# A two-layer megakernel: expert pairs at six per five steps from step 98, V and the first shared chunk before the first score

### What does this kernel compute?

```python
xn = layernorm(x)
x = x + ssm(xn) + ffn0(xn)                      # layer 0
xn = layernorm(x)
# layer 1: attention, B=2, N=1024, 16 heads of 8
energy = einsum('bhqd,bhkd->bhqk', q, k) + bias[None]
att = softmax(energy / (sqrt(C) * temp))
out = einsum('bhqk,bhkd->bhqd', att, v) -> (B, N, C) @ Wp + bp
# layer 1: 64 experts, top 8 of each token, plus the shared MLP
rw = route(xn, gate_w, gate_bias)               # 8 weights per token
expert_out = vmap(lambda g, u, d: silu(x @ g.T) * (x @ u.T) @ d.T)(Wg, Wu, Wd)
routed = einsum('eth,te->th', expert_out, rw)
shared = silu(x @ Sg.T) * (x @ Su.T) @ Sd.T
x = x + out + routed + shared
```

### Which lines change?

The pairs go from steps 88 to 183, one a step, to steps 98 to 177, six in five steps. The V projection and the gate and up of the first shared chunk stand before the first score on TensorE, with V in banks 2 and 3, and the shared MLP is eight steps earlier. ScalarE issues only the first set of stacked K rows; the others go by SyncE's queue, the third set in steps 37 and 53. Corner loads are issued early, the first weights of the experts at step 69. Rows of the pairs are loaded from GpSimd's queue, with six buffers instead of eight, and returned rows have six buffer sets instead of four. The additions start at step 182 + 23/4 instead of 188 + 13/2 and follow one another more closely.

```diff
--- before.py
+++ after.py
@@ -66,14 +66,14 @@
 E1, I1, TOPK, GROUPS, TOPG = 64, 88, 8, 8, 4
 MT = TOK * TOPK // P + E1
 PAIRS = MT // 2
-YBUFS = 4
+YBUFS = 6
 LAG = 28
 BLOCKS = HEADS * QT * 2
 STEPS = BLOCKS + LAG
-PAIRS_FROM, PAIR_STEPS = 88, 96
+PAIRS_FROM, PAIR_STEPS = 98, 80
 PAIRS_TO = PAIRS_FROM + PAIR_STEPS
-XBUFS, WBUFS, CORNERS = 8, 5, 4
-SHARED_AT = 6
+XBUFS, WBUFS, CORNERS = 6, 5, 4
+SHARED_AT = -2
 WCOLS = 2 * I1 + DIM
 
 
@@ -113,8 +113,8 @@
 def routed_step(n):
 
     t, k = divmod(n, TOPK)
-    step = PAIRS_TO + 4 + 13 * (t + 1) // 2 + 4 * k // 5
-    return step if step <= BLOCKS else BLOCKS + 3 * (step - BLOCKS) // 2
+    step = PAIRS_TO + 4 + 23 * (t + 1) // 4 + 2 * k // 3
+    return step if step <= BLOCKS else BLOCKS + 8 * (step - BLOCKS) // 5
 
 
 SLOTS = MT + 8
@@ -266,7 +266,7 @@
         flipped = sb("flipped", [P, P], BF16)
 
         PW = 2 * P
-        m_x = act_flat.rearrange("p (b i d) -> p b i d", b=XBUFS, i=2)
+        m_x = act_flat[:, 0:XBUFS * 2 * P].rearrange("p (b i d) -> p b i d", b=XBUFS, i=2)
         m_y = xsT[:, LEN:2 * LEN].rearrange("p (b a d) -> p b a d", b=4, a=2)
         m_xT = [w[:, :, :].rearrange("p a n -> p (a n)") for w in (w_dn, w_out)]
         m_th = zeros[:, :].rearrange("p (b n) -> p b n", b=2)
@@ -442,6 +442,10 @@
                     sp.dma_start(d_y0[(j - 3) * P:(j - 2) * P], y0[(j - 3) % 2]).then_inc(y0_out[(j - 3) % 2], 16)
                 before = now
 
+            sp.wait_ge(run_out, 16)
+            for n in range(2):
+                for side in range(2):
+                    load_corner(sp, side, n)
             sp.wait_ge(read, READS * (WINDOWS - FIRST_KEPT))
             sp.wait_ge(u_ready, WINDOWS)
             for dst, name in ((w_gate1, "w_gate1"), (w_q, "w_q"), (w_k, "w_k"), (minus, "minus"), (gbias, "gbias"), (w_v, "w_v"),
@@ -458,14 +462,9 @@
             sp.wait_ge(fills, 32)
             sp.wait_ge(parts_out[0], 16 * PARTS)
             stack_rows(sp, 0, 0)
-            sp.wait_ge(run_out, 16)
-            load_corner(sp, 0, 0)
             sp.wait_ge(stacked[0], 16 * STACKS)
             stack_rows(sp, 1, 0)
-            load_corner(sp, 0, 1)
-            for n in range(2):
-                load_corner(sp, 1, n)
-            stack_rows(sp, 2, 0)
+            stack_rows(sp, 1, 1)
 
             def expert(j):
                 return bass.ds(sp.value_load(etab[0:1, j:j + 1], min_val=0, max_val=E1 - 1), 1)
@@ -477,12 +476,6 @@
                 for a in range(2):
                     sp.dma_start(m_w[:, p % WBUFS, a, :], A["w_1"][expert(2 * p + a)].rearrange("a p n -> p (a n)")).then_inc(mw_in[p % WBUFS], 16)
 
-            def load_rows(p):
-
-                if p >= XBUFS:
-                    sp.wait_ge(mxT_psum, p - XBUFS + 1)
-                sp.dma_start(m_x[:, p % XBUFS, :, :], d_xs[p * PW:(p + 1) * PW].rearrange("(p i) d -> p i d", i=2)).then_inc(mx_in[p % XBUFS], 16)
-
             def maxima_rows(n):
 
                 sp.wait_ge(nmT_ready, n + 1)
@@ -495,9 +488,6 @@
                     sp.dma_start(Qs[HALF * b + MAXROW:HALF * b + KROWS, n * LEN:(n + 1) * LEN].rearrange("k (q n) -> k q n", q=QT),
                                  d_nm[n, QT * b:QT * (b + 1)].rearrange("q k n -> k q n")).then_inc(nm_in[n % 2], 16)
 
-            sp.wait_ge(etab_ready, 1)
-            for p in range(WBUFS):
-                load_weights(p)
             for step in range(STEPS):
                 block = step - LAG
                 if step % 16 == 2 and 0 < step // 16 <= HEADS:
@@ -507,14 +497,13 @@
                 if step == 6:
                     sp.wait_ge(unit_psum, UNIT["scores", 3, 1] + 1)
                     load_corner(sp, 0, 2)
-                if step == PAIRS_FROM:
-                    sp.wait_ge(scattered, 16 * TILES * TOPK)
-                    sp.wait_ge(sdn_psum, CHUNKS)
-                    for p in range(XBUFS + 2):
-                        load_rows(p)
+                if step in (37, 53):
+                    stack_rows(sp, 2, (37, 53).index(step))
+                if step == 69:
+                    sp.wait_ge(etab_ready, 1)
+                    for p in range(WBUFS):
+                        load_weights(p)
                 for p in pairs_of(step):
-                    if p + XBUFS + 2 < PAIRS:
-                        load_rows(p + XBUFS + 2)
                     if p + WBUFS < PAIRS:
                         load_weights(p + WBUFS)
             for k in range(4):
@@ -594,7 +583,19 @@
                     pool.wait_ge(y_used, t - YBUFS + 1)
                 pool.indirect_dma_start(ybuf[t % YBUFS][k], None, d_ys, bass.IndirectOffsetOnAxis(ap=slots[:, t, k:k + 1], axis=0)).then_inc(y_in[t % YBUFS], 16)
 
+            def load_rows(p):
+
+                if p >= XBUFS:
+                    pool.wait_ge(mxT_psum, p - XBUFS + 1)
+                pool.dma_start(m_x[:, p % XBUFS, :, :], d_xs[p * PW:(p + 1) * PW].rearrange("(p i) d -> p i d", i=2)).then_inc(mx_in[p % XBUFS], 16)
+
+            pool.wait_ge(scattered, 16 * TILES * TOPK)
+            pool.wait_ge(sdn_psum, CHUNKS)
+            for p in range(XBUFS + 2):
+                load_rows(p)
             for p in range(PAIRS):
+                if p + XBUFS + 2 < PAIRS:
+                    load_rows(p + XBUFS + 2)
                 pool.wait_ge(my_ready, p + 1)
                 pool.dma_start(d_ys[p * PW:(p + 1) * PW].rearrange("(a p) d -> p a d", a=2), m_y[:, p % 4, :, :]).then_inc(my_out[p % 4], 16)
             for k in range(4):
@@ -709,11 +710,10 @@
             sc.wait_ge(fills, 32)
             sc.wait_ge(parts_out[1], 16 * PARTS)
             sc.wait_ge(bp_added, 1)
-            for n in range(len(HEAD_SETS)):
-                stack_rows(sc, n, 1)
+            stack_rows(sc, 0, 1)
             for g in range(TILES // TB):
                 sc.wait_ge(v_psum, g + 1)
-                sc.activation(V[:, TB * g:TB * g + TB, :, 0:HD], bank[6 + g % 2].rearrange("p (t h d) -> p t h d", t=TB, h=HEADS), ACT.Copy).then_inc(v_copied, 1)
+                sc.activation(V[:, TB * g:TB * g + TB, :, 0:HD], bank[2 + g % 2].rearrange("p (t h d) -> p t h d", t=TB, h=HEADS), ACT.Copy).then_inc(v_copied, 1)
             for c in range(CHUNKS):
                 for m in range(2):
                     sc.wait_ge(sgu_psum, 2 * c + m + 1)
@@ -962,11 +962,33 @@
             last.then_inc(etab_psum, 1)
 
 
+            def values(g):
+
+                if g >= 2:
+                    pe.wait_ge(v_copied, g - 1)
+                for q in range(TB):
+                    t = g * TB + q
+                    last = pe.matmul(bank[2 + g % 2][:, q * P:(q + 1) * P], xn1T[:, t * P:(t + 1) * P], w_v, start=True, stop=True)
+                last.then_inc(v_psum, 1)
+
+            def shared_gate_up(c, m):
+
+                if c:
+                    pe.wait_ge(sact_ready, 2 * c + m - 1)
+                pe.matmul(bank[m][0:I1, :], w_sh[:, m * I1:(m + 1) * I1], xn1T[:, c * CHUNK:(c + 1) * CHUNK], start=True, stop=True)
+                pe.matmul(bank[6 + m][0:I1, :], w_sh[:, (2 + m) * I1:(3 + m) * I1], xn1T[:, c * CHUNK:(c + 1) * CHUNK],
+                          start=True, stop=True).then_inc(sgu_psum, 1)
+
             pe.wait_ge(part_ready, 2 * CHUNKS * PARTS)
+            for g in range(TILES // TB):
+                values(g)
+            pe.wait_ge(etab_ready, 1)
+            pe.wait_ge(slots_ready, 1)
+            shared_gate_up(0, 0)
+            shared_gate_up(0, 1)
+            pe.wait_ge(v_copied, TILES // TB)
             pe.wait_ge(stacked[0], 16 * STACKS)
             pe.wait_ge(run_in, 32)
-            pe.wait_ge(etab_ready, 1)
-            pe.wait_ge(slots_ready, 1)
 
 
             def unit_bank(u):
@@ -1047,25 +1069,6 @@
                     last = pe.transpose(out[:, q * P:(q + 1) * P], OT[:, q * P:(q + 1) * P], ident[:, :])
                 last.then_inc(unit_psum, 1)
 
-            def values(g):
-
-                if g >= 2:
-                    pe.wait_ge(v_copied, g - 1)
-                for q in range(TB):
-                    t = g * TB + q
-                    last = pe.matmul(bank[6 + g % 2][:, q * P:(q + 1) * P], xn1T[:, t * P:(t + 1) * P], w_v, start=True, stop=True)
-                last.then_inc(v_psum, 1)
-
-            def shared_gate_up(c, m):
-
-                if c == 0:
-                    pe.wait_ge(v_copied, TILES // TB)
-                else:
-                    pe.wait_ge(sact_ready, 2 * c + m - 1)
-                pe.matmul(bank[m][0:I1, :], w_sh[:, m * I1:(m + 1) * I1], xn1T[:, c * CHUNK:(c + 1) * CHUNK], start=True, stop=True)
-                pe.matmul(bank[6 + m][0:I1, :], w_sh[:, (2 + m) * I1:(3 + m) * I1], xn1T[:, c * CHUNK:(c + 1) * CHUNK],
-                          start=True, stop=True).then_inc(sgu_psum, 1)
-
             def shared_down(c, half):
 
                 if half == 0:
@@ -1137,8 +1140,6 @@
                     maxima_turned(step // 16 - 1)
                 if block % 16 == 4 and block > 16:
                     products_turned(block // 16 - 1)
```

(3 more changed lines are left out.)

### What does the profiler show before the change?

The page is one execution under the profiler, slowest core; times in us unless marked ns, Lnnn a source line. Parts: engine busy times, 40 slices in busy tenths (PEclk is TensorE's granted clock), DMA queues, the critical chain, the costliest instruction groups (busy, mean ns, idle before and its releaser), DMA issues.

```text
span 1171.2 us, 18949 instructions
## 1 busy us (share of the span) xinstructions
PE 942.8 (80%) x5806; PEld 574.5 (49%) x5806; DVE 948.5 (81%) x1993; ACT 705.3 (60%) x1316; POOL 397.9 (34%) x409
## 2 busy tenths in 40 slices
PE   0835389999999887578777799999999998777794
PEld 0513278888888774243122255566565663112222
DVE  7389999999999947756688899877676777998954
ACT  0587877888888404211466666666676676555582
POOL 0239400000000501177776312222222224777663
PEclk9967689999999998878699999999999999998988
DMA  8800012112110110398223366667767753333212
GB/s 291 298 19 16 9 43 71 55 57 71 55 56 28 36 29 36 122 181 198 51 75 61 71 178 173 186 185 187 203 189 197 187 171 75 67 67 65 50 47 62
DMA packets 104237, 123.49 MB, mean 105 GB/s; under 512 B 17427, under 2 KB 81899, under 8 KB 104107
## 3 DMA queue, kind: packets, MB, share of 16 engines
q1 hardware_dynamic: 77685, 82.15, 24.1%
q0 software_dynamic: 13824, 31.48, 8.8%
q10 hardware_dynamic: 12630, 8.65, 7.1%
HBM read 79.49 MB, written 43.13 MB: 105 GB/s over the span
## 4 chain that ended last, share of the span: by engine, by line
PE 51%; DVE 34%; ACT 7%; issue 5%; ACTq 2%; DMA 1%; SPq 0%; DVEq 0%
DVE arena L1272 11%; PE psum L1033 9%; DVE nmh L1444 8%; PE psum L1101 6%; PE psum L864 6%; ACT arena L653 5%; DVE arena L1275 5%; PE psum L989 5%; PE psum L1112 4%; PE psum L1014 4%; PE psum L1090 2%; DVE resid L1509 2%; ACTq L373 2%; PE psum L930 2%; PE psum L1022 2%
## 5 line engine op out<-in xcount | busy, mean ns | idle before, releaser
L1444 DVE TENSOR_REDUCE nmh<-psum 128x1 f32<-128x512 f32 x512 | 332.0, 686 | 99.8 <-PE psum L989 87.4
L653 ACT ACTIVATE arena<-arena,ABC 128x256 f32<-128x256 f32 x608 | 254.5, 496 | 47.3 <-PE psum L864 24.2
L864 PE MATMUL psum<-arena 128*128 128x256 f32 x1024 | 230.5, 384 | 16.3 <-DVE arena L1275 9.2
L864 PEld LDWEIGHTS psum<-arena 128*128 128x128 f32 x1024 | 194.9, 193 | 45.2 <-DVE arena L1275 13.6
L1272 DVE SCALAR_TENSOR_TENSOR arena<-arena,decay 128x512 f32<-128x512 f32 x302 | 212.9, 747 | 2.8 <-ACT arena L653 2.4
L989 PE MATMUL psum<-arena 51*128 51x512 bf16 x512 | 104.0, 400 | 70.0 <-DVE nmh L1444 56.0
L599 POOL DMA_DIRECT2D d_ys<-xsT x96 | 68.4, 713 | 252.8 <-ACT xsT L749 248.6
L584 POOL DMA_INDIRECT d_xs<-xsT,slots x128 | 124.6, 973 | 79.4 <-issue 79.4
L595 POOL DMA_INDIRECT arena<-d_ys,slots x128 | 122.8, 959 | 51.6 <-issue 37.2
L1275 DVE TENSOR_SCALAR arena<-arena 128x512 f32<-128x512 f32 x304 | 115.6, 424 | 0.0
L1014 PE MATMUL psum<-arena 51*128 51x512 bf16 x512 | 104.0, 403 | 4.8 <-ACT up L728 2.1
(11 more groups left out here) (246 smaller groups left out, 1436.3 us busy)
## 6 DMA issues: line engine op xcount, KB each, us to landing
arena<-in_w SPq DMA_DIRECT2D x192, 152.0 KB, 3.1
d_xs<-zeros SPq DMA_DIRECT2D x50, 256.0 KB, 2.1
arena<-d_xs SPq DMA_DIRECT2D x96, 128.0 KB, 3.0
d_ys<-xsT POOLq DMA_DIRECT2D x96, 128.0 KB, 3.2
corner_p<-d_runs ACTq DMA_DIRECT2D x27, 192.0 KB, 6.2
w_gu<-in_w_gu SPq DMA_DIRECT2D x13, 256.0 KB, 2.7
up<-in_w_gu SPq DMA_DIRECT2D x12, 256.0 KB, 2.7
d_parts<-arena SPq DMA_DIRECT2D x6, 512.0 KB, 2.8
```

The lines of the kernel that those rows point to most:

```text
L653: last = sc.activation(of_state(w, c), both_ways(w, h), ACT.Copy, scale=ABC[:, 1, c:c + 1])
L864: last = pe.matmul(bank[5 + v % 2][:, 2 * h * P:2 * (h + 1) * P], diagC[:, c, :], of_state(w, c), start=(c == 0), stop=(c == CH - 1))
L1444: dve.tensor_reduce(nmh[:, n % 2, b * QT + q, a:a + 1], bank[(2, 3, 5)[u % 3]].rearrange("p (a n) -> p a n", a=1), X, ALU.max, negate=True ...
```

### How long did it take before?

| | before |
|---|---|
| time, median of 3 runs | 1170.57 us (1170.0 to 1171.96) |
| the profiled execution's own time | 1172.98 us |
| its span | 1171.2 us |
| mean granted TensorE clock | 0.929 of full speed |
| TensorE busy | 942.8 us (80%) |
| VectorE busy | 948.5 us (81%) |
| ScalarE busy | 705.3 us (60%) |
| GpSimd busy | 397.9 us (34%) |
| maxima, L1444 on VectorE, 512 of them | mean 686 ns |
| additions of returned rows, L1509 on VectorE, 128 | median 343 ns, 997.7 to 1168.1 us |
| gathers of returned rows, L595 on GpSimd, 128 | median 952 ns, 982.0 to 1152.9 us |
| last block's product with V (L1033) | starts at 1147.74 us |

### What was predicted before the run?

The bound differs by stretch: TensorE with pairs, VectorE in late steps. Start -7, pairs and late steps +13, tail -7 sum to -1 us, a warmer clock perhaps 1 or 2 more: 1168 us, 8 in 10 between 1156 and 1183.

### Did it help?

Slower: a run takes 0.73% more time than it did.

| | before | after |
|---|---|---|
| time, median of 7 runs | 1170.57 us (1165.87 to 1172.29) | 1176.55 us (1172.84 to 1181.05) |
| ratio to before | | 1.0073, 95% interval 1.0048 to 1.0097 |
| the profiled execution's own time, span | 1172.98, 1171.2 us | 1176.55, 1174.5 us |
| TensorE, VectorE, GpSimd busy | 942.8, 948.5, 397.9 us | 944.0, 946.7, 452.7 us |

The kernel became slower by 0.7%. The engines' sums hardly changed, except that GpSimd now issues the 96 row loads.

The account below looks back on a forecast made before the run.

Parts of the forecast that it names:

- the squeeze: Pairs in the attention loop: 21 us less in the paired stretch, 17 us more for ten unpaired steps before it.
- Eighty steps with 96 pairs make 282 us instead of 303: 21 us less.: Paired stretch of the attention loop: TensorE needs 1.30 us for a step and 1.85 us for a pair.
- strongest way to a slower time: Two pairs in each fifth step: the second waits for the first, 1 us in each of 16, about 1184 us.
- The start: Up to the first 22 steps: score 4 us later, about 11 us of work gone, 7 us saved.
- A warmer TensorE clock: In the start: it may add another 1 or 2 us of gain.
- The row loads: Loads of the pairs' rows: moving them to GpSimd's queue should be neutral.
- Late steps: Late attention steps, VectorE busy: six more steps and denser additions over 74 steps cost 17 us.
- tail: After the last step: about 28 remaining additions become 8, 7 us less.
- Six sets of returned-row buffers: Returned rows: six buffers instead of four only relieve GpSimd, which is not what VectorE waits for; no size given.

### Why was the prediction wrong?

The prediction was 1168 us, 1156 to 1183, a small gain; the kernel took 1176.55 us, 0.7% slower.

**The main cause: the squeeze.** Putting 96 expert pairs into 80 steps instead of 96 frees 16 steps of the attention loop, and these cost more outside the paired stretch than they save inside. The paired stretch went from 308.96 to 293.66 us, 15.3 less, 0.96 us for each step taken out. Outside, ten steps before it took 15.9 us, steps 78 to 88 took 1.6 us more, and six steps behind it took 10.8 us. That is 13 us lost between steps 78 and 184. With pairs and additions at their old steps and the new start, the same 106 steps took 328.7 us: 3.7 more than before, 9.4 less than in the changed kernel. In kernels that both had the additions at their old steps, putting the pairs alone back at one a step lowered the ratio to the kernel before from 1.0039 to 0.9975, by 7.5 us. Squeezed further, to 64 steps, the stretch saved another 19.3 us while the 16 freed steps took 26.8, 1.68 us each.

**The step that failed: "Eighty steps with 96 pairs make 282 us instead of 303: 21 us less."** It measured 294 instead of 309, 15 us less. The two stretches, before (steps 88 to 184) and after (98 to 178); the numbers behind the length are the busy times of TensorE's products and weight loads, VectorE, ScalarE and GpSimd, then granted clock, DMA share, GB/s:

```profile
670.66:979.62 308.96, 298.25 (x2286) 184.70 (x2286) 236.73 (x454) 206.98 (x385) 68.44 (x96) 1.00 0.68 182
```

```profile
682.17:975.83 293.66, 276.95 (x2130) 178.60 (x2129) 213.43 (x413) 190.31 (x369) 118.18 (x185) 1.00 0.68 188
```

TensorE's busy time fell by 21.3 us, just as predicted, but its idle time rose from 10.7 to 16.7 us. The prediction priced a pair as 3.15 us of a paired step less 1.30, so it took the idle time as fixed, and put nothing in its sum for two pairs in one step. (Beside this, both stretches are some 6 us longer than priced, since their first steps are slow: in steps 98 to 103 of before, VectorE is busy 17.0 of 17.4 us, with the weights' operations among others. This cancels.)

The work was priced well: over steps 108 to 178 TensorE was busy 3.08 us a step with one pair and 3.42 with 1.2, and 3.97 over steps 108 to 158 with 1.5 in the kernel squeezed further, which fits 1.31 us for a step and 1.77 for a pair (predicted 1.30 and 1.85). But its idle time grew with the density, 0.063, 0.181 and 0.239 us a step. By the code, the gate and up of a pair are written to the same bank of PSUM as those of the pair before it, so they wait for that pair's second product on VectorE, and this waits for ScalarE's tanh. What TensorE's matmuls waited for over steps 108 to 178 (total us, times, longest), before:

```profile
PE psum L1101 <- DVE arena L1502: 1.0, 1, 1.0
```

and after:

```profile
PE psum L1104 <- DVE arena L1503: 4.7, 8, 1.2
PE psum L1093 <- ACT xsT L749: 4.0, 7, 0.6
PE psum L1104 <- DMA arena<-in_w: 1.0, 1, 1.0
```

L1503 is the second product, L1104 the gate and up of the next pair, L1093 the transpose of a pair's rows, L749 the copy of an earlier pair's output. These 9.7 us make up most of the 12.6 us of idle time. VectorE's own waits for tanh grew too, first before, then after:

```profile
DVE zeros L1498 <- ACT zeros L742: 24.4, 60, 0.5
```

```profile
DVE zeros L1499 <- ACT zeros L742: 45.9, 63, 2.1
```

The prediction named this as its strongest way to a slower time, two pairs in one step, at 1 us in each of 16 steps. It was 8.2 us for the 14 two-pair steps here (12.6 us idle against 4.4), 0.6 us each. With all two-pair steps put where products with V stand between the two pairs, idle fell to 8.6 us, and the total stayed (ratio 1.0077, interval 1.0060 to 1.0094).

The Trainium skill bears on this (Perfetto Trace Analysis, Identifying the Most-Contended Engine): it calls TensorE's matmul busy share not a good measure of how near the roofline a kernel is, and points to the FLOPs done against the peak and the busy share of weight loads. Nearness to the roofline was not at issue here, but stalls were: the matmul share fell with density, 98%, 95%, 94%, and so showed them, while the share of weight loads was 61%, 61%, 63%.

**The start was right in size, its clock was not.** It was to save 7 us. Steps 0 to 38 took 78.8 instead of 87.9 us, and the first score came no later after the code ahead of it, where 4 us had been allowed. The profiled execution came to step 0 3 us later all the same, so 6 us were left at step 38. A warmer TensorE clock was to add 1 or 2 us, and did not come: over steps 0 to 38 the granted clock was 0.74 against 0.78 before. It was higher at first, 1.00 against 0.78 from 500 to 520 us, and lower behind that, 0.63 against 0.87 from 520 to 560. With pairs and additions at their old steps the kernel kept only 3 us of the start (ratio 0.9975, an interval that just reaches 1): it came to step 88 at 659.6 us, 4 us after the last scatter was issued, and TensorE waited for the first rows.

**The row loads were not neutral.** With the rows issued by SyncE in the changed schedule the kernel was 0.56% slower than with GpSimd (1.0129 against 1.0073), since SyncE waits for maxima at step 98 ahead of the first load. This gain hid a part of the squeeze's cost.

**Late steps and tail.** Six more late steps and denser additions were to cost 17 us, 12 of it the six steps and the rest the additions, against 7 back in the tail. The six steps took 10.8 us. Steps 184 to 255 took 3.4 us more than in the kernel before, at nearly the same granted clock (0.917 and 0.911), and the tail gave 7.4. With the additions at their old steps and all else as changed, the same steps took 8.3 us less, but at a clock of 0.961; between executions with the same additions this stretch took from 132.6 us (clock 0.961) to 137.5 (0.911), with VectorE's busy time the same within 0.3 us. That kernel's total was lower by 0.34% (1.0039 against 1.0073), with overlapping intervals. So the traces, compared at the same clock, put the denser additions at a gain of about 4 us net, the totals put them at a loss, and the sign stays open.

Six sets of returned-row buffers instead of four relieved GpSimd, whose waits for VectorE's additions fell from 12.0 to 0.3 us, and in neither kernel does the trace show VectorE waiting ahead of an addition, as predicted.

The profiled executions add up so: start 6.0 us gained, pairs and freed steps 13.0 lost, late steps 3.8 lost up to the last exponential, tail 7.4 gained, 3.4 us slower in all; the medians differ by 6.0, and the execution profiled of before was 2.4 us above its median. By ratios, the squeeze and its additions cost 0.98% (11.5 us) where the prediction had 6, and the rest gained 0.25% (3 us) where it had 7.

What stays open, beside the additions: whether the changed start itself makes step 0 come 3 us later. Four of six profiled executions with it came at 503.3 to 504.7 us, two at 499.6 and 500.9, against 500.3 and 499.8 with the old start. In those four the granted clock from 410 to 480 us was 0.83, in the others 0.90, and corner loads are now issued ahead of this time on SyncE's queue. No run separates the two.

### What carries over to other kernels?

When work is moved out of a stretch that one engine fills, price it on both sides: what it saves inside is at most that engine's share of it (here 1.30 us a step, of which 0.96 were saved), and outside it costs the whole step, bound by another engine (1.6 to 1.8 us). Dense packing of dependent work can also raise the full engine's idle time, as it did here, so measure two densities before extrapolating a third. Compare two traces of a stretch only with their granted clocks beside them. Before moving a start, look at which waits stand ahead of the first load in the issuing queue's program, and at when its data are written.

### What did the runs show of the hardware?

Two executions of the same instructions can reach the same point almost 4 us apart with different granted clocks. From 410 to 480 us the clock was 0.83 in the profiled execution of the changed kernel and 0.90 in that of the kernel with the old pairs, whose program is the same up to the loop, and the first maxima started at 503.33 and 499.55 us. Moving a DMA issue from SyncE to GpSimd cost GpSimd 0.56 us each (53.3 us for 96) and slowed nothing in the paired stretch: 3.15 us a step either way at one pair a step, 251.8 us against 251.6 and 252.2 with SyncE's queue at six pairs in five steps.
